# Shared-expert units set between the transposes and the router products of the last batch's four token tiles

## The diff under test

The queues of three engines are reordered in the tail; no instruction is added or taken away. On TensorE one upward unit of batch 2 (4, 5, 6, 7) now stands between each tile's transposes and its router products. ScalarE and VectorE read these units in the matching places; units 6 and 7 come ahead of the last router products, and the reading of unit 6 comes ahead of the exponential's place in the queue.

```diff
--- before.py
+++ after.py
@@ -1335,17 +1335,17 @@
             unit(last - 1, 2, psS[1])
             unit(last - 1, 3, psS[2])
             prep(last, 0)
-            prep(last, 1)
             unit(last - 1, 4, psW)
             logits(last, 0)
+            prep(last, 1)
+            unit(last - 1, 5, psS[0])
+            logits(last, 1)
             prep(last, 2)
-            logits(last, 1)
+            unit(last - 1, 6, psS[1])
+            logits(last, 2)
             prep(last, 3)
-            unit(last - 1, 5, psS[0])
-            logits(last, 2)
+            unit(last - 1, 7, psS[2])
             logits(last, 3)
-            unit(last - 1, 6, psS[1])
-            unit(last - 1, 7, psS[2])
             unit(last - 1, 8, psW)
             unit(last - 1, 9, psS[0])
             pe.wait_ge(s_route, CHOICES)
@@ -1706,14 +1706,14 @@
             rows_hi(last, 0)
             prepared(last, 0)
             rows_hi(last, 1)
+            up_read(last - 1, 4)
             prepared(last, 1)
-            up_read(last - 1, 4)
             rows_hi(last, 2)
             prepared(last, 2)
+            up_read(last - 1, 6)
             rows_hi(last, 3)
             prepared(last, 3)
             read_logits(TB * last + 3)
-            up_read(last - 1, 6)
             act.wait_ge(s_route, SHIFTED)
             act.activation(prob, prob, ACT.Exp).then_inc(s_route, 1)
             up_read(last - 1, 8)
@@ -1893,19 +1893,19 @@
             silu(last - 1, 3)
             rows_lo(last, 0)
             normed(last, 1)
+            silu(last - 1, 4)
             rows_lo(last, 1)
-            silu(last - 1, 4)
             normed(last, 2)
+            silu(last - 1, 5)
             rows_lo(last, 2)
             normed(last, 3)
-            silu(last - 1, 5)
+            silu(last - 1, 6)
             rows_lo(last, 3)
 
             dve.wait_ge(s_one, 7)
             dve.wait_ge(s_lg, NT)
             link(dve.tensor_reduce(top[:], logit[:], AX.X, ALU.max))
             dve.tensor_tensor(prob, logit[:], wide(top[:]), ALU.subtract).then_inc(s_route, 1)
-            silu(last - 1, 6)
             dve.wait_ge(s_route, CHANCES)
             link(dve.tensor_reduce(top[:], prob, AX.X, ALU.add))
             link(dve.reciprocal(top[:], top[:]))
```

## What the kernel has to compute

```python
def _L1_ffn_ref(x, gate_w, w1, w2, w3, sw1, sw2, sw3):
    def _swiglu(t, wa, wb, wo):
        h = jax.nn.silu(t @ wa.T) * (t @ wb.T)
        return h @ wo.T
    t = x.reshape(-1, DIM)                                # 2048 tokens, 512 wide
    scores = jax.nn.softmax(t @ gate_w.T, axis=-1)        # the router, 16 experts
    weights, indices = jax.lax.top_k(scores, TOP_K)       # two of them
    y = jnp.zeros_like(t)
    for e in range(N_EXPERTS):
        w_e = jnp.sum(jnp.where(indices == e, weights, 0.0), axis=-1)
        y = y + _swiglu(t, w1[e], w3[e], w2[e]) * w_e[:, None]
    z = _swiglu(t, sw1, sw3, sw2)                         # the shared expert
    return (y + z).reshape(shape)
...
x = x + jnp.tanh(g_xattn[1]) * _L1_xattn_ref(_layernorm(x, axis=-1), ctx_512, ctx_512, L1_xattn_Wc, L1_xattn_bc)
x = x + jnp.tanh(g_ffn[1]) * _L1_ffn_ref(_layernorm(x, axis=-1), ...)
```

## Where the time went without the edit

| quantity | value |
|---|---|
| time, median of 3 runs | 1220.76 us (1220.15 to 1221.7) |
| the profiled execution's own time, its span | 1216.33 us, 1214.7 us |
| busy over the span: PE, VectorE, ScalarE, GpSimd | 82%, 54%, 50%, 53% |
| 785 to 806 us: PE busy, granted clock | 12.48 of 21.00 us, 0.83 |
| 806 to 830 us: PE busy, granted clock | 21.32 of 24.00 us, 0.94 |
| 830 to 870 us: PE busy, granted clock | 37.71 of 40.00 us, 1.00 |
| 870 to 885 us: PE busy, granted clock | 12.29 of 15.00 us, 0.77 |
| transposes of the last batch's tile 0 start | 784.58 us |
| last router products end (805.06 + 1.36) | 806.42 us |
| first scatter of tokens, first matmul of the mixture | 833.60 us, 893.51 us |

### One profiled run, no edit

One profiled execution on the slowest core, in us unless ns is written; L12 is line 12 of the kernel. 1 busy time (PEld: TensorE's weight loads), 2 busy tenths in 40 slices (PEclk: granted clock), 3 DMA queues, 4 the chain that ended last, 5 costly groups with the idle time before them and its releaser, 6 DMA issues. The chain is left out here.

```text
span 1214.7 us, 21175 instructions
## 1 busy us (share of the span) xinstructions
PE 994.5 (82%) x7200; PEld 539.7 (44%) x7295; DVE 659.6 (54%) x1267; ACT 610.4 (50%) x1037; POOL 639.3 (53%) x646
## 2 busy tenths in 40 slices
PE   5732899999579987898999899979879999899910
PEld 3310344444235554554555555434335555455500
DVE  4998888888568866455665652556311111111225
ACT  3697588887558976676756564221112222222200
POOL 1110232323128986896978599344625351898155
PEclk9875899999758999999989999989889999999955
DMA  9311601111199510210110020533766563988257
GB/s 349 131 69 69 251 33 52 63 42 63 22 313 394 193 23 18 54 21 4 36 36 1 2 53 18 163 85 129 262 176 174 154 200 107 270 270 251 70 169 255
DMA packets 130968, 153.22 MB, mean 126 GB/s; under 512 B 82064, under 2 KB 87952, under 8 KB 129872
## 3 DMA queue, kind: packets, MB, share of 16 engines
q1 hardware_dynamic: 111760, 98.13, 26.3%
q0 software_dynamic: 12224, 42.74, 10.6%
q10 hardware_dynamic: 6912, 11.41, 2.6%
HBM read 81.71 MB, written 55.85 MB: 113 GB/s over the span
## 5 line engine op out<-in xcount | busy, mean ns | idle before, releaser
L1737 DVE TENSOR_REDUCE mid_mx<-mid_psM 128x1 f32<-128x512 f32 x256 | 168.2, 683 | 39.9 <-PE mid_psM L1122 38.3
L1575 ACT ACTIVATE routed_place<-mid_psS 128x512 f32<-128x512 f32 x256 | 148.2, 600 | 65.7 <-PE mid_psS L1133 64.5
L1437 POOL TENSOR_TENSOR routed_place<-routed_place 128x512 bf16<-128x512 f32 x161 | 169.6, 1082 | 6.3 <-ACT routed_place L1575 6.3
L2004 POOL TENSOR_TENSOR routed_place<-routed_place 128x3840 bf16<-128x3840 f32 (+1 forms) x22 | 107.3, 4888 | 34.1 <-DMA routed_place<-in_w2T 34.0
L709 PE MATMUL first_psG<-first_wgv,first_hqT 128*128 128x512 bf16 x481 | 113.1, 386 | 11.0 <-ACT ffn_sg L774 9.6
L2209 DVE TENSOR_TENSOR moe_hT<-moe_psH,moe_hT 128x256 bf16<-128x256 f32 x40 | 17.0, 425 | 184.8 <-ACT moe_hT L2175 184.8
L1122 PE MATMUL mid_psM<-mid_KT,routed_place 96*128 96x512 bf16 x256 | 106.3, 419 | 8.4 <-DVE mid_mx L1737 4.8
L1133 PE MATMUL mid_psS<-routed_place,mid_KT 98*128 98x512 bf16 x256 | 100.5, 396 | 4.1 <-ACT routed_place L1575 3.3
L2109 PE MATMUL moe_psA<-routed_place,routed_xin 128*128 x480 | 84.6, 327 | 13.5 <-POOL routed_place L2006 5.8
L2181 ACT ACTIVATE moe_y<-moe_psY 128x512 f32<-128x512 f32 x40 | 23.9, 597 | 136.6 <-PE moe_psY L2129 136.6
L2129 PE MATMUL moe_psY<-routed_place,moe_hT 128*128 (+1 forms) x340 | 84.4, 392 | 3.7 <-DVE moe_hT L2210 2.5
(11 more groups left out here) (297 smaller groups left out, 2108.7 us busy)
## 6 DMA issues: line engine op xcount, KB each, us to landing
tokens_sorted<-mid_hT SPq DMA_DIRECT2D x12, 1024.0 KB, 13.8
experts_out<-moe_y ACTq DMA_DIRECT2D x40, 256.0 KB, 2.2
routed_place<-in_w1T POOLq DMA_DIRECT2D x12, 704.0 KB, 5.7
routed_place<-in_w3T POOLq DMA_DIRECT2D x12, 704.0 KB, 6.9
first_raw<-in_w_gvT SPq DMA_DIRECT2D x4, 2048.0 KB, 22.5
experts_out<-mid_hT SPq DMA_DIRECT2D x8, 1024.0 KB, 13.9
first_raw<-in_whole SPq DMA_DIRECT2D x1, 6200.0 KB, 17.2
routed_place<-in_w2T POOLq DMA_DIRECT2D x12, 512.0 KB, 7.8
```

The lines of the kernel that those rows point to most:

```text
L1437: pool.tensor_tensor(E_lo[n % 3][:, c0:c1], E[n % 3][:, c0:c1], E_hi[n % 3][:, c0:c1], ALU.subtract).then_inc(s_elp, 1)
L1575: act.activation(E[n % 3][:, j * CH:(j + 1) * CH], psS[q % 3][:], ACT.Exp, scale=HEAD_SCALE).then_inc(s_e, 1)
L1737: dve.tensor_reduce(mx[:, G % 2, h, i:i + 1], psM[n % 2][:], AX.X, ALU.max, negate=True).then_inc(s_mx, 1)
L2004: last = eng.tensor_tensor(r.wlo[:, slot, at], r.w[:, slot, at], r.whi[:, slot, at], ALU.subtract)
```

## On the chip

The kernel now needs 0.63% less time.

The changed kernel takes 1209.28 us (median of 11 runs, 1206.5 to 1215.02); the kernel before takes 1216.75 us over the 11 runs beside it (1214.93 to 1221.7). The ratio is 0.9937 with a 95% interval of 0.9918 to 0.9956: 7.5 us less by the medians. The first three runs of the kernel before, whose median was 1220.76, were on the slow side of its scatter; 25 more runs of it in the experiments have a median of 1216.66.

What follows compares the result with a forecast made beforehand. TensorE was taken to be held by waits for normalisation and the router's result, not by its work. An exponential 8.0 us sooner less 0.8 for the clock gave 1220.8 - 7.2 = 1213.6; predicted 1213.5 us, between 1210 and 1218.

Steps and rivals of the forecast that it cites:

- The starting time: Time of the whole kernel before the change, taken as 1220.8 us, from which the forecast gain was subtracted.
- The dense TensorE: Last four tiles: TensorE nearly without pauses, 4.37 us a tile, last router products ending at 802.1 instead of 806.4 us.
- The chain ahead of the normalisation: Transposes wait 3.34 and 2.66 us for VectorE's normalisation, behind a gating, a tanh, a copy and router products.
- The exponential's place in ScalarE's queue: Router's exponential stood behind unit 6's tanh, which waited 3.75 us for TensorE; now at about 803.4, 8.0 us sooner.
- The gain at the ranks: After the choices: VectorE's chain from the exponential stays as it is, so the ranks come 8.0 us sooner.
- the clock's price: After TensorE's wait for the choices, lengthened from 1.97 to some 4.5 us, the clock may fall, costing 0.8 us.
- the sum of 7.2: Whole kernel: 8.0 us gained by the earlier exponential less 0.8 us for the clock, 7.2 us net.
- The strongest way to no gain: After the longer pause the clock stays low for some 36 matmuls, each 0.23 us longer; takes back 8 us, leaving 1221.
- That scatter and mixture both follow the choices: Behind the router: ranks, scatter and mixture all move by the same 8.0 us as the choices.
- ScalarE's wait for the row buffers: Weaker way to no gain: ScalarE waits for the two row buffers' transfers, costing some of the 8 us.

## Afterwards

### Why the gain came near the forecast and the time did not

The main cause of the gain is where four units of the shared expert, upward work of 12 matmuls each that TensorE owed anyway, stand while the last four token tiles are prepared for the router. Units 4 and 5 stood among the tiles before too, but not where TensorE waited, and unit 5 kept the last tile's router products back; units 6 and 7 stood behind the last products. Now one unit runs behind each tile's transposes, while VectorE and ScalarE make ready what TensorE needs next. Between 785 and 806 us TensorE was busy 12.48 of 21.00 us at a granted clock of 0.83; with the change it is busy 20.42 us at 1.00. Counted from the first tile's transposes, the last router products end 5.52 us sooner (21.84 to 16.32), the ranks (TensorE's matmuls that count the tokens of each expert, once the experts are chosen) come 9.03 us sooner (35.52 to 26.49) and the mixture of experts 6.77 us sooner (108.93 to 102.16), and the kernel takes 7.5 us less (1216.75 to 1209.28, ratio 0.9937, 0.9918 to 0.9956).

The forecast was 1213.5 us, between 1210 and 1218, from a gain of 7.2 us. Point by point:

- **The starting time failed.** It is the step that put the forecast off. The sum was taken off 1220.76 us, the median of three runs, and that was 4 us above what the same kernel shows in 11 runs (1216.75) and in 25 others (1216.66, 1213.85 to 1221.07). 1216.75 less the forecast gain would have been 1209.6, and 1209.28 was measured. The profile of the kernel before held a warning: its own profiled execution took 1216.33 us. A range that is to hold a time has to hold the scatter of the starting point too.
- **The dense TensorE was right, but density is not what brings the products forward.** Four tiles at 4.37 us each were to bring the end of the last router products to 802.1 us; they ended at 801.89, in an execution that came to this stage 1 us later. The tiles overlap, so that they took 16.32 us where the sum had 17.5. With units 6 and 7 put back behind the products TensorE was busy only 12.52 of 16.10 us, and the products ended as early.
- **The chain ahead of the normalisation was read rightly for one wait of two.** Both waits of the transposes were put down to a gating that waits for a tanh. That holds for the wait of 3.34 us. Ahead of the normalisation that ended the wait of 2.66 us stood no gating but a subtraction on the tile before, of 1.50 us, and the normalisation itself took 1.82 us.
- **The exponential's place in ScalarE's queue was named as a gain of its own, and is none by itself.** With the exponential alone put ahead of the tanh it waited behind, it came 3.7 us sooner, the ranks did not move (35.50 against 35.52 us) and the kernel took 1215.66 us, ratio 1.0006. VectorE's chain from the exponential to the ranks did keep its length under the full change (8.69 us before, 8.92 after). But it follows the exponential only when TensorE is ready: it holds the readings of units 7 and 8, and with the exponential alone moved the reading of unit 7 waited 1.20 us for TensorE. The gain takes TensorE's units 6 and 7 ahead of the last router products as well. With those two put back behind the products, unit 6's tanh again ahead of the exponential, and units 4 and 5 alone left between the tiles, the products still ended as early (16.10 against 16.32 us), but the ranks came 4.44 us later than with the full change and the kernel took 1215.29 us. So the new places of units 4 and 5 bring the router products forward; the early units 6 and 7 clear the way from the products to the ranks.
- **The gain at the ranks was 9.03 us, not 8.0, and the clock's price 2.3 us, not 0.8.** The first comes in the main from the overlap of the tiles. The two errors nearly cancel, and it is luck that the sum of 7.2 stood so close to the 6.8 of the trace. The longer pause was foreseen (4.5 us; it is 4.98), and so was a fall of the clock behind it, but the 0.8 us was put down without a working. The two units after the ranks took 7.51 us where they had taken 5.34, for 4.27 us of it at a granted clock of 0.50. The wait itself lies off the path, as forecast; the first of the two units does not, since VectorE reads it in the middle of its work on the tokens' places (where each token goes in the scatter), and waited 2.99 us for it where it had waited 0.85. With 18 useless matmuls in the pause the two units took 5.34 us again, the scatter came 2.34 us and the mixture 2.92 us sooner, and the kernel took 1204.63 us: the loss is one of the clock, not of the order.
- **The strongest way to no gain did not happen.** The clock was to stay low for some 36 matmuls. It was low from 812.46 to about 816.7 us, for about ten matmuls, and then full again. The Trainium skill, page "TensorE: Matmul & The Clock Gate", section "Wait — 56ns, not 53.3ns?", gives 426.7 ns from the start of one matmul of 512 columns to the next at 1.2 GHz and 215.7 ns at 2.4 GHz. This trace agrees: in the slow stretch the weight loads start 0.43 us apart. The 18 filling matmuls, at the full clock, took 4.05 us, which less the last one's 0.38 is 0.216 each for the other 17.
- **That scatter and mixture both follow the choices was half right.** The scatter follows them, behind VectorE's work on the places. The mixture follows TensorE: with 15 matmuls of the last downward unit left out it started 3.18 us sooner, with the scatter where it was. The sum survived because TensorE's queue waits for the choices too, so its work behind them moved by the same amount.
- **ScalarE's wait for the row buffers did not come.** Tile 2's row half began at 793.71 us, as soon as its normalisation ended at 793.67 (791.85 + 1.82).

### What to carry to other kernels

Where a small serial stage leaves the bottleneck engine in pauses, put into them the work that it owes anyway, and choose the pieces that stand next on the chain behind the stage, not only as many as fill it. Before a reordering of one queue is credited, look for a second chain that ends at the same place; here an exponential moved alone gained nothing until TensorE's units moved with it. Price a longer wait of TensorE by the clock behind it, look whether the units that then run slowly are read on the path, and take the starting time from enough runs to know its scatter.

### What the runs showed of the hardware

The wait alone does not tell whether the clock falls. After a wait of 1.97 us for the choices, the next 23 matmuls took 5.34 us in the kernel before, at a granted clock of 1.00, and 7.03 us in the kernel with units 4 and 5 alone between the tiles, where the clock was 0.56 for the 3.85 us from the end of the wait; with the exponential alone moved, after 1.96 us, they took 5.34, and after 1.09 us, with the pause filled, 5.34 as well. One thing that differed lies further back. In both of the first two kernels units 6 and 7, behind the router products, began at the lower clock: 2.85 us at 0.52 in the first, 5.08 us at 0.50 in the second (the 23 matmuls took 6.69 and 7.83 us). Then 9.0 and 7.9 us at 1.00 followed, up to the wait. Why one fell behind the wait and the other did not is open; no run here separates it.

VectorE's normalisation of a tile took 0.55 us with GpSimd idle and 1.82 us beside GpSimd's subtraction over the expert weights; its own subtraction of two operands in SBUF (L1783) went from 0.69 to 1.49 us. From the timeline of the changed kernel:

```profile
786.20 0.69 DVE L1783 TENSOR_TENSOR routed_xin<-routed_xin 128x512 bf16<-128x512 f32 x1
...
787.00 0.55 DVE L1779 TENSOR_SCALAR routed_xin<-kept_X,kept_mv,mid_rstd 128x512 f32<-128x512 f32 x1
...
791.15 8.28 POOL L2004 TENSOR_TENSOR routed_place<-routed_place 128x960 bf16<-128x960 f32 x4
...
791.85 1.82 DVE L1779 TENSOR_SCALAR routed_xin<-kept_X,kept_mv,mid_rstd 128x512 f32<-128x512 f32 x1
...
793.59 0.68 DVE L1805 SCALAR_TENSOR_TENSOR mid_h<-mid_psS,mid_sg 128x512 f32<-128x512 f32 x1
...
794.37 1.49 DVE L1783 TENSOR_TENSOR routed_xin<-routed_xin 128x512 bf16<-128x512 f32 x1
```

The product that reads one operand from PSUM (L1805) kept its 0.68 us in the same stretch. The Trainium skill, page "GPSIMD Engine Reference", section "1. Specifications", says that GpSimd shares its SBUF interfaces with VectorE and that instructions of VectorE in a two-port mode or with two SBUF inputs contend for them. The rows agree for the subtraction and for the product; in which mode the normalisation ran, no row shows. With a unit behind each set of transposes this lengthening no longer stops TensorE for more than 0.25 us.
